# Three expert routers with the router weight loaded and four batches moving per product

**Profile.** How to read it: one execution, slowest core, us unless ns; L and a number is a source line. 1 busy time by engine, 2 the same in 40 slices (tenths; PEclk the granted TensorE clock), 3 DMA queues, 4 the chain that set the end, 5 groups by cost and what they waited for, 6 DMA issues and landing times. The chain is left out here.

```text
span 1958.6 us, 48656 instructions
## 1 busy us (share of the span) xinstructions
PE 1682.2 (86%) x14909; PEld 1344.1 (69%) x14909; DVE 1291.2 (66%) x3775; ACT 1074.4 (55%) x3606; POOL 932.7 (48%) x1084
## 2 busy tenths in 40 slices
PE   5688567999999998388489999899958999888999
PEld 4555345888888887388366666778845555567888
DVE  3388787566666664224568888577737989866555
ACT  1466213766767665055277777344437777753443
POOL 5488543333333332364366665233369888722220
PEclk9999999999999998599689999799978999988999
DMA  7133115997000001022100000000000000000000
GB/s 265 58 91 92 33 51 77 129 128 75 0 0 0 0 0 44 27 73 77 40 10 9 9 8 8 1 1 1 1 14 18 15 16 15 11 5 1 13 13 20
DMA packets 132438, 70.96 MB, mean 36 GB/s; under 512 B 46192, under 2 KB 122880, under 8 KB 131936
## 3 DMA queue, kind: packets, MB, share of 16 engines
q1 hardware_dynamic: 129824, 64.32, 16.4%
q0 software_dynamic: 2496, 5.13, 0.8%
HBM read 43.24 MB, written 26.18 MB: 35 GB/s over the span
## 5 line engine op out<-in xcount | busy, mean ns | idle before, releaser
L1284 ACT ACTIVATE a_prob<-bank,a_neg_max 128x128 f32<-128x128 f32 x1024 | 281.9, 423 | 35.6 <-DVE a_neg_max L1063 35.1
L908 ACT ACTIVATE a_prob<-bank,a_neg_max 128x128 f32<-128x128 f32 x512 | 180.7, 379 | 126.3 <-DVE a_neg_max L829 126.3
L1063 DVE TENSOR_REDUCE a_neg_max<-bank 128x4 f32<-128x512 f32 x256 | 164.2, 684 | 75.6 <-PE bank L1188 75.6
L1198 PE MATMUL bank<-ident,a_prob 128*128 128x128 f32 x1024 | 164.7, 285 | 35.0 <-DVE a_probT L1070 26.1
L885 POOL TENSOR_TENSOR a_prob<-a_prob,a_rden 128x512 f32<-128x512 f32 x128 | 130.6, 1040 | 124.0 <-DVE a_rden L867 123.9
L1032 POOL TENSOR_TENSOR a_qk_rstd<-a_qk_var,minus_half 128x32 f32<-128x32 f32 x32 | 173.7, 5429 | 27.7 <-DVE a_normed L1101 26.6
L1198 PEld LDWEIGHTS bank<-ident,a_prob 128*128 128x128 f32 x1024 | 114.6, 143 | 72.8 <-ACT a_prob L1284 35.0
L172 POOL TENSOR_TENSOR a_ln_rstd<-a_ln_var,minus_half 128x1 f32<-128x1 f32 x96 | 53.2, 554 | 219.4 <-DVE a_ln_var L167 219.4
L829 DVE TENSOR_REDUCE a_neg_max<-bank 128x4 f32<-128x512 f32 x128 | 82.5, 687 | 102.3 <-PE bank L744 99.1
L1996 DVE TENSOR_TENSOR mlp_wact<-mlp_act,mlp_choice 128x512 f32<-128x512 f32 x128 | 88.7, 693 | 92.9 <-PE bank L1805 92.5
L1839 ACT ACTIVATE mlp_sil<-bank 128x512 f32<-128x512 f32 x128 | 76.6, 599 | 122.9 <-DVE mlp_act L1989 86.3
(11 more groups left out here) (380 smaller groups left out, 4626.3 us busy)
## 6 DMA issues: line engine op xcount, KB each, us to landing
expert_rows<-a_zeros SPq DMA_DIRECT2D x16, 1088.0 KB, 15.8
m_mb<-running_max_rows SPq DMA_DIRECT2D x32, 256.0 KB, 3.3
f_w<-in_experts SPq DMA_DIRECT2D x64, 64.0 KB, 1.8
a_cv<-in_ctxT SPq DMA_DIRECT2D x64, 64.0 KB, 1.8
mlp_x_slot<-expert_rows SPq DMA_DIRECT2D x46, 64.5 KB, 2.1
mlp_w<-in_f_w1b SPq DMA_DIRECT2D x8, 258.0 KB, 4.2
X<-in_x SPq DMA_DIRECT2D x4, 512.0 KB, 4.9
ctxT<-in_ctxT SPq DMA_DIRECT2D x1, 2048.0 KB, 10.5
```

The lines of the kernel that those rows point to most:

```text
L908: ins = nc.scalar.activation(prob[:, h, odd, i * P:(i + 1) * P], R.bank[2 + odd][:, i * P:(i + 1) * P], ACT.Exp, bias=neg_max[:, odd, i:i ...
L1063: V.tensor_reduce(neg_max[:, q, :], sc, AX.X, ALU.max, negate=True).then_inc(s["maxed"], 1)
L1198: mm = T.transpose(R.bank[TURN_BANK][:, i * P:(i + 1) * P], prob[:, d, q, i * P:(i + 1) * P], R.ident[:, :])
L1284: ins = nc.scalar.activation(prob[:, d, q, i * P:(i + 1) * P], R.bank[2 + q][:, i * P:(i + 1) * P], ACT.Exp, bias=neg_max[:, q, i:i + 1])
```

**Old kernel.**

- median of 3 runs: 1961.87 us (1957.24 to 1965.38)
- profiled execution, its own time: 1960.35 us
- span of its records: 1958.6 us
- mean granted TensorE clock: 0.947
- TensorE products, busy: 1682.2 us (86%)
- VectorE / ScalarE / GpSimd busy: 1291.2 / 1074.4 / 932.7 us

**Computes.**

```python
def _L1_ffn_ref(hidden_states, wg_red, wg, w1, b1, w2, b2):      # 8 experts, the best one
    x = hidden_states.reshape(-1, c)
    xr = x @ wg_red.T
    wg_unit = wg / jnp.maximum(jnp.linalg.norm(wg, axis=1, keepdims=True), EPS)
    logits = xr @ wg_unit.T
    gates = jax.nn.softmax(logits, axis=1)
    indices_s = jnp.argmax(gates, axis=1)
    scores = jnp.max(gates, axis=1)
    ...                                                          # h @ w2[e] + b2[e] of the chosen expert, times its score

def _L2_ffn_ref(...):                                            # 16 experts, four of two groups
    logits = jnp.einsum('th,eh->te', x_flat, gate_weight)
    scores = jax.nn.sigmoid(logits)
    ...                                                          # choice of four experts by score + bias
    act = jax.nn.silu(g) * u
    expert_out = jnp.einsum('tei,ehi->teh', act, down_proj)
    y = jnp.einsum('teh,te->th', expert_out, combine)

def _L3_ffn_ref(...):                                            # as layer 2, its own weights
    logits = xf @ router_weight.T
    scores = jax.nn.sigmoid(logits)
    ...
```

**Patch.** The router becomes the loaded weight, widened to 32 columns with zeros or with columns that nobody reads. Four batches (512 columns) move per product, and four such products write to the four groups of 32 partitions of one bank: two rounds of four products for the 32 batches. The logits then have experts on partitions. ScalarE copies the first bank to SBUF and VectorE the second, four transposes each turn them back to tokens on partitions, and what read the logits before reads the turned banks through a strided view, now in two halves. In layer 1 one more group of row turns stands between the router's products and its transposes, and three behind them.

```diff
+def columns_of_batches(T, R, bank, r, w, first=True, last=True, x=None):
+
+    x = R.XNT if x is None else x
+    for j in range(4):
+        b = 16 * r + 4 * j
+        mm = T.matmul(bank[32 * j:32 * j + 32, :], w[:, 0:32], x[:, b:b + 4, :].rearrange("p b t -> p (b t)"),
+                      start=first, stop=last)
+    return mm
+
+
+def of_tokens(bank, n):
+
+    return bank[:, :].rearrange("p (i j e) -> p j i e", i=4, j=4)[:, :, :, 0:n]
+
+
+def in_turn(ap):
+
+    return ap.rearrange("p (j i) e -> p j i e", j=4)
...
-        wr = m.sb("router", E)
+        wr = m.sb("router", 32)
...
+        logitsT = h
...
                     .then_inc(s_pe, 1)
                 turn_rows(2, 4)
                 pe.wait_ge(s_dve, 6)
-                for b in range(B):
-                    mm = T.matmul(R.bank[6][:, b * E:(b + 1) * E], R.XNT[:, b, :], wr[:, :], start=True, stop=True)
-                mm.then_inc(s_pe, 1)
-                turn_rows(4, B // 4)
+                for r in range(2):
+                    columns_of_batches(T, R, R.bank[2 + r], r, wr).then_inc(s_pe, 1)
+                turn_rows(4, 5)
+                for r in range(2):
+                    pe.wait_ge(s_copied[r], 1)
+                    for i in range(4):
+                        mm = T.transpose(R.bank[6 + r][:, i * P:(i + 1) * P], logitsT[:, r, i * P:(i + 1) * P],
+                                         R.ident[:, :])
+                    mm.then_inc(s_logits, 1)
+                turn_rows(5, B // 4)
                 pe.wait_ge(s_mask, 1)
                 every = mask[:, :, :].rearrange("p k b -> p (k b)")
                 T.matmul(R.bank[4][:, 0:B * E], R.upto[:, :], every, start=True, stop=True).then_inc(s_ranked, 1)
...
                 S.preload_act_table(ACT.Exp)
                 store_rows(0, 4)
-                act.wait_ge(s_dve, 8)
+                act.wait_ge(s_pe, 3)
+                S.activation(logitsT[:, 0, :], R.bank[2][:, :], ACT.Identity).then_inc(s_copied[0], 1)
+                store_rows(4, 5)
+                act.wait_ge(s_dve, 11)
                 S.activation(gate[:, :, :], lg[:, :, :], ACT.Exp).then_inc(s_act, 1)
-                store_rows(4, B // 4)
+                store_rows(5, B // 4)
                 S.preload_act_table(ACT.Gelu)
 
                 def copy_x(n):
...
                 V = nc.vector
                 link = Chain(dve, s_dve)
                 R.arrived(dve, "f1_wg")
+                V.memset(wr[:, :], 0.0).then_inc(s_blank, 1)
+                dve.wait_ge(s_blank, 1)
                 link(V.tensor_tensor(sq[0:E, :], W["wg"][0:E, :], W["wg"][0:E, :], ALU.mult))
                 link(V.tensor_reduce(nrm[0:E, 0:1], sq[0:E, :], AX.X, ALU.add))
                 link(V.tensor_scalar(nrm[0:E, 0:1], nrm[0:E, 0:1], 1e-8, None, ALU.max))
...
                 dve.wait_ge(s_pe, 1)
                 link(V.tensor_copy(wgT[0:16, :], R.bank[4][0:16, 0:E]))
                 dve.wait_ge(s_pe, 2)
-                link(V.tensor_copy(wr[:, :], R.bank[5][:, 0:E]))
-                dve.wait_ge(s_pe, 3)
-                logits = R.bank[6][:, 0:B * E].rearrange("p (b e) -> p b e", e=E)
-                link(V.tensor_reduce(best[:, :], logits, AX.X, ALU.max))
-                link(V.tensor_tensor(lg[:, :, :], logits, bcast_last(best[:, :], E), ALU.subtract))
+                link(V.tensor_copy(wr[:, 0:E], R.bank[5][:, 0:E]))
                 dve.wait_ge(s_pool, 7)
-                link(V.tensor_copy(const[:, :], const_i[:, :]))
+                V.tensor_copy(const[:, :], const_i[:, :]).then_inc(s_dve, 1)
+                link.k += 1
+                dve.wait_ge(s_pe, 4)
+                V.tensor_copy(logitsT[:, 1, :], R.bank[3][:, :]).then_inc(s_copied[1], 1)
+                for r in range(2):
+                    part = slice(16 * r, 16 * r + 16)
+                    dve.wait_ge(s_logits, r + 1)
+                    logits = of_tokens(R.bank[6 + r], E)
+                    link(V.tensor_reduce(best[:, part].rearrange("p (j i) -> p j i", j=4), logits, AX.X, ALU.max))
+                    V.tensor_tensor(in_turn(lg[:, part, :]), logits,
+                                    best[:, part].rearrange("p (j i) -> p j i", j=4).unsqueeze(3)
+                                    .broadcast_to([P, 4, 4, E]), ALU.subtract).then_inc(s_dve, 1)
+                    link.k += 1
                 dve.wait_ge(s_act, 1)
                 link(V.tensor_reduce(score[:, :], gate[:, :, :], AX.X, ALU.add))
                 link(V.reciprocal(score[:, :], score[:, :]))
...
+        logitsT = sil
...
                     mm.then_inc(s["y"], 1)
 
                 R.arrived(pe, f"g{kind}_router")
-                for b in range(B):
-                    mm = T.matmul(R.bank[7][:, b * E:(b + 1) * E], R.XNT[:, b, :], W["router"][:, :], start=True,
-                                  stop=True)
-                mm.then_inc(s_logits, 1)
+                for r in range(2):
+                    columns_of_batches(T, R, R.bank[4 + r], r, W["router"]).then_inc(s_logits, 1)
+                for r in range(2):
+                    pe.wait_ge(s_copied[r], 1)
+                    for i in range(4):
+                        mm = T.transpose(R.bank[6 + r][:, i * P:(i + 1) * P], logitsT[:, r, i * P:(i + 1) * P],
+                                         R.ident[:, :])
+                    mm.then_inc(s_turned, 1)
                 R.arrived(pe, f"g{kind}_down")
                 pe.wait_ge(s_high, 2)
                 pe.wait_ge(s_split, 2)
...
                 for half, w in ((gate_half, W["gate"]), (up_half, W["up"])):
                     nc.scalar.activation(half[0][:, :], w[:, :], ACT.Identity).then_inc(s_high, 1)
                 act.wait_ge(s_logits, 1)
-                nc.scalar.activation(score[:, :, :].rearrange("p b e -> p (b e)"), R.bank[7][:, :], ACT.Sigmoid) \
-                    .then_inc(s_score, 1)
+                nc.scalar.activation(logitsT[:, 0, :], R.bank[4][:, :], ACT.Identity).then_inc(s_copied[0], 1)
+                for r in range(2):
+                    act.wait_ge(s_turned, r + 1)
+                    nc.scalar.activation(in_turn(score[:, 16 * r:16 * r + 16, :]), of_tokens(R.bank[6 + r], E),
+                                         ACT.Sigmoid).then_inc(s_score, 1)
                 nc.scalar.preload_act_table(ACT.Silu)
                 st = [(silu, 1), (copy, 3 + AHEAD)]
                 if not last:
...
                 gr = group[:, :, :].rearrange("p b g -> p (b g)")
 
                 def choose():
-                    dve.wait_ge(s_score, 1)
+                    dve.wait_ge(s_score, 2)
                     R.arrived(dve, f"g{kind}_bias")
                     link(V.tensor_tensor(choice[:, :, :], score[:, :, :], bcast_mid(W["bias"][:, :], B), ALU.add))
 
...
                 for n, (half, w) in enumerate(((gate_half, W["gate"]), (up_half, W["up"]))):
+                    if n == 1:
+                        dve.wait_ge(s_logits, 2)
+                        V.tensor_copy(logitsT[:, 1, :], R.bank[5][:, :]).then_inc(s_copied[1], 1)
                     dve.wait_ge(s_high, n + 1)
                     V.tensor_tensor(half[1][:, :], w[:, :], half[0][:, :].bitcast(F32), ALU.subtract) \
                         .then_inc(s_split, 1)
...
-            weight(f"g{k}_router", 16), weight(f"g{k}_bias", 16)
+            weight(f"g{k}_router", 32), weight(f"g{k}_bias", 16)
...
         "l2_bqk": c(np.stack([n("L2_xattn_bq").reshape(-1), n("L2_xattn_bk").reshape(-1)], 1)),
         "l3_q": n("L3_xattn_Wq"), "l3_kv": n("L3_xattn_Wkv"), "l3_o": n("L3_xattn_Wp"), "l3_bo": n("L3_xattn_bp"),
         "l3_gb": c(np.stack([np.tile(n("L3_xattn_ln_g"), 16), np.tile(n("L3_xattn_ln_b"), 16)], 1)),
-        "g2_router": c(n("L2_ffn_gate_weight").T), "g2_bias": n("L2_ffn_e_bias"),
-        "g3_router": c(n("L3_ffn_router_weight").T), "g3_bias": n("L3_ffn_router_bias"),
+        "g2_router": c(np.pad(n("L2_ffn_gate_weight").T, ((0, 0), (0, 16)))), "g2_bias": n("L2_ffn_e_bias"),
+        "g3_router": c(np.pad(n("L3_ffn_router_weight").T, ((0, 0), (0, 16)))), "g3_bias": n("L3_ffn_router_bias"),
     }
     for k, (gate, up, down) in {"g2": ("L2_ffn_gate_proj", "L2_ffn_up_proj", "L2_ffn_down_proj"),
                                 "g3": ("L3_ffn_w_gate", "L3_ffn_w_up", "L3_ffn_w_down")}.items():
```

More of the change, by code:

```diff
@@ L1367, in phase_l1_ffn @@
             m.sem(n) for n in ("link", "var_ready", "rstd_ready", "normed_ready", "tail", "stored"))
+        s_copied, s_logits, s_blank = [m.sem(f"copied{r}") for r in range(2)], m.sem("logits"), m.sem("blank")
+        logitsT = h
         W = R.w["f1"]
@@ L1774, in phase_gated_ffn @@
         combine = choice
-        s_high, s_split, s_logits, s_score, s_made, s_route = (
-            m.sem(n) for n in ("high", "split", "logits", "score", "made", "route"))
+        s_high, s_split, s_logits, s_score, s_made, s_route, s_turned = (
+            m.sem(n) for n in ("high", "split", "logits", "score", "made", "route", "turned"))
```

(2 more changed lines are left out.)

**Forecast.** Serial routers on TensorE, 13.7 to 13.8 us each, were taken to hold up the feed-forwards. Two gated phases 11.2 us plus first feed-forward 2.7 us made 13.9 us off: 1948.5 us, range 1941 to 1957.

**After the run.** The kernel now needs 1.5% less time.

| | before | changed |
|---|---|---|
| median | 1963.51 us (1957.24 to 1965.38, 4 runs) | 1933.36 us (1931.06 to 1934.53, 4 runs) |
| ratio | | 0.9851, 95% interval 0.9825 to 0.9876 |
| the same on another chip | 1961.02 us | 1933.83 us, ratio 0.9863 (0.9844 to 0.9883) |
| span of the profiled execution | 1958.6 us | 1932.4 us |
| mean granted TensorE clock | 0.947 | 0.958 |

What follows compares the result with a forecast made beforehand.

Steps and rivals of the forecast that it cites:

- this mechanism: Each of three routers: a serial TensorE stretch of 13.7 to 13.8 us; gated feed-forwards get 7.7 us instead, 6.1 us off each.
- the products on four column groups: Routers: the four 512-column products run together at the 1.2 GHz clock, so two rounds cost about 3.8 us.
- The strongest way to the other side: Routers: 512-column passes do not run together, 13.6 us plus transposes and copies, about 5 us per router, 1976 us; slower 0.07.
- the price of a transpose: Behind each router's products: eight added transposes cost 2 x 1.95 us, 3.9 us.
- three row turns: Layer 1: 3 x 1.95 us still precede the ranking product, which begins near 794.4 instead of 797.09, 2.7 us sooner.
- the split of the up weights: Gated feed-forwards: the weight split is already done at 1238.6, so no time was charged for it.
- the forecast's sum: Whole kernel: 11.2 us from two gated phases plus 2.7 us from the first feed-forward, 13.9 us off, some 0.7%.
- The second step: the clock: Layers 2 and 3: the clock may stay low for more of the expert products; only 0.5 us taken back.
- VectorE's routing: Gated feed-forwards, just after the clock rises: VectorE is busy 7.26 of 7.80 us, so its routing sets that stretch.
- The wait for the copies: Gated feed-forwards: waiting for the copies of the logits hides behind the second round of products, with no time charged.

**Why the forecast had the direction and half the size.**

**The main cause.** Each of three routers held TensorE, and all that follows it, for 13.7 to 13.8 us. The grouped products do it in 3.6 us at the same clock (3.2 in layer 1, where the clock rose in them), and turning the logits back costs about 2 us more. In layers 2 and 3 the first expert product starts 5.8 us after the router instead of 13.6, and in layer 1 the ranking product comes 9.2 us sooner. The forecast had this mechanism and its direction: the products on four column groups were put at 3.8 us and took 3.2 to 3.64, and with one of the four groups at work alone they took 3.59, so they do run together. The strongest way to the other side, that they would not, did not come about. The Trainium skill advises this change in TensorEngine Tiling (Array Packing), Performance Considerations: with a narrow moving operand, swap the operands and tile the columns, up to four times. The trace agrees, with 13.8 us against 3.64 in layer 2.

**The step that failed: the price of a transpose.** The forecast charged 2 x 1.95 us for eight transposes and 3 x 1.95 us for three row turns, from a row "1.95 us, x8" taken for one turn of four. An fp32 product leaves two records, and the reading gave a transpose two as well. It leaves one, and the row was two turns merged. The view by line of the kernel before has the count: eight turns of four, 32 records.

```profile
L1465 PE MATMUL bank<-ident,XNT x32: 421/421/476, 774.5 to 796.3; 128*128 128x128 f32 x32
```

So four transposes took 0.97 us at the lower clock, half of what was charged. Put right, layers 2 and 3 gain 13.8 - 3.8 - 1.95 = 8.05 us each where the forecast had 6.1, and in layer 1 the three row turns (2.9 us, not 5.85) are off the path: the logits set the ranking product, and they come 13.8 - (3.8 + 0.97 + 1.95) = 7.1 us sooner where 2.7 was forecast. That makes 23.2 us. The kernel with the changed schedule, but with eight products of the old form in the grouped ones' place, bears the sum out where it can be read: the first expert product came 7.95 us sooner in each of layers 2 and 3, the ranking product 8.0 us sooner, and the eight transposes took 2.06 us. Its time was 1938.91 us against 1961.41 for the kernel before beside it, 22.5 off; that this is so near 23.2 is in part luck, for its three stages were 27.7 us shorter and the rest of the program some us longer. With the transposes issued twice sixteen of them took 1.97 us at the full clock, and the time was the same within its spread (1933.60 against 1933.83 us). The forecast also put the split of the up weights at nothing; VectorE now does it behind its copy of the logits, and the first expert product waited for it, 0.30 us in layer 2 and 0.68 in layer 3. (From the median of 1961.87 us the forecast's sum gives 1948.0 us, not 1948.5.)

**The second step: the clock, with the wrong sign.** The forecast took 0.5 us back for each of layers 2 and 3, since the clock might stay low for more of the expert products. It rose by the end of the transposes instead, or, in a second profile, just behind the first expert product. Before, the expert products ran at 0.50 for their first 5.8 us, and 5.6 us passed from the first of them to the second multiply, for which VectorE waited 1.29 us on TensorE; now they run at 1.00 and it is 3.4. So it was not yet VectorE's routing that set this part, as the forecast had it. The earlier rise gives 2.2 us in layer 2 and 2.5 in layer 3. In layer 1 the router's products, one row turn and the transposes took 4.7 us, partly at the full clock, where the corrected sum has 6.7, and the ranking product came 9.2 us sooner instead of 7.1. With these the 23.2 us become 30.0; by the rows it is 29.4 (9.2, 10.0 and 10.2 us in layers 1, 2 and 3), and 27 to 30 were measured. What the form of the products adds through the clock is smaller than the surplus of 13 to 16 us made it look: grouped products swapped for old ones of the same length left the clock at 0.50 through the transposes and, in layers 2 and 3, into the expert products, and cost 1.2, 1.4 and 0.9 us in layers 1, 2 and 3. By the medians it is about 5 us (1938.91 against 1933.36 and 1933.83 us), though the intervals of the ratios (0.9853 to 0.9904 for the swapped products, 0.9825 to 0.9876 and 0.9844 to 0.9883 for the change) overlap.

**What was right.** The wait for the copies hides as forecast, but for 0.2 us in layer 3. And VectorE's routing sets the stretch from the second multiply on: to the last step of the routing weights it is 24.3 us in layer 2 before and after, so what was won ahead of it is kept, and that step comes 10 us sooner in each of layers 2 and 3. At the end of the two feed-forwards 8.7 and 11.6 us are left (202.5 to 193.8 us, 201.6 to 190.0), in a second profile 10.1 and 9.9.

**What to carry to other kernels.**

Where many small products share a narrow operand, load that one and stream the wide one on all four column groups; take the price from a row of the same engine at the same clock, and count its records against the program's loop before dividing, since a merged row may hold several units and a product and a transpose leave different numbers of records. A surplus with a clock that rose beside it need not be the clock's: here the schedule without the grouped products, with the clock low for longer, kept some 22 of 27 to 30 us.

**What the runs showed of the hardware.**

- A busy TensorE does not by itself have the full clock. In the old routers it was busy nearly all the time at 0.50: 13.80 of 13.80 us in layer 1, 13.53 of 13.60 in layer 2 and 13.58 of 13.70 in layer 3. Behind the grouped products, which ran for 3.6 us, the clock was 0.60 over the transposes and then 1.00 (in a second profile 0.50 and then 0.97); behind the same length of old products it was 0.50 for 4.0 and 4.8 us more, of expert products. In one run it fell from a mean of 0.85 to 0.50 within a stretch of old products without a pause. The Trainium skill, TensorE: Matmul & The Clock Gate, Part 1, says that the lower clock is the default and that activity releases it; the rise behind the grouped products agrees, and the old routers show that a busy engine in the profile can be held at the lower one.
- With one column group of four at work the clock came back in the same place as with all four: layer 2 had 0.74 in the transposes and 1.00 behind them.
- Four fp32 products on four column groups took the time of one: sixteen passes of 512 columns in 3.64 us, four in 3.59.
- A transpose of 128 x 128 fp32 is one record, 0.24 us apart at 0.50 (1.94 us for eight) and 0.12 to 0.13 us at the full clock (1.06 us for eight, 1.97 us for sixteen).
